# Early-fusion block on one core: patch pixels reordered on the host and split a step ahead, in place of reordering and transposing them on the chip

## The chip, the core and the metric

The kernel runs on one core of a Trainium2 chip. The metric is device time in microseconds (us), first to last instruction of one execution. The core has five engines that work side by side, each through its own list of instructions in order: TensorE (PE; its weight loads are listed as PEld), VectorE (DVE), ScalarE (ACT), GpSimd (POOL) and SyncE (SP, which here only issues DMA transfers). They wait for one another through semaphores.

## The reference

Inputs are 64 images `x` of 3 x 224 x 224 and 64 text blocks `txt` of 32 x 256, all float32.

```python
h = _L0_tok_ref(x, L0_tok_W_embed, L0_tok_b_embed, L0_tok_pos_embed)
h = jnp.concatenate([h, txt], axis=1)                       # 196 patches + 32 text rows = 228
h = h + _L0_attn_ref(_layernorm(h, axis=-1), Wq, Wk, Wv, Wo, bo)   # 16 heads of 16, causal
h = h + _L0_ffn_ref(_layernorm(h, axis=-1), w_up, w_down)   # ternary weights, gelu, RMS scaling
```

The part that the change touches is the patch embedding. Each image is cut into 14 x 14 patches of 16 x 16 pixels in 3 channels, and each patch of 768 numbers is multiplied by a 768 x 256 matrix:

```python
patches = raw_pixels.reshape(B, C, NP_SIDE, PATCH, NP_SIDE, PATCH)
patches = patches.transpose(0, 2, 4, 1, 3, 5).reshape(B, NUM_PATCHES, PATCH_DIM)
x = jnp.einsum('bnd,de->bne', patches, W_embed) + b_embed
```

## The kernel before, in words

**Pairs and steps.** Images are handled in pairs: 32 pairs, `NPAIR`. A step `t` of the program works on four pairs at once, in a software pipeline: the embedding, layer norm, queries and keys of pair `t` (flag `A`), the row maxima of the scores and the values of pair `t - 1` (`Bm`), the exponentials, weighted values and their division for pairs `t - 1` and `t - 2` (`Cc`), and the output projection and feed-forward part of pair `t - 3` (`Dd`). There are 33 steps and an `ending()`. From step 3 to step 31 all four are live.

**Rounds.** A step has six rounds, `k` = 0 to 5. Each engine has a hand-written `step` that says what it does in each round. In round `k` PE first computes `scores_rows(k)` (scores with a causal mask, from which DVE takes maxima, `maxima_unit`, `mx`) and later `scores_columns(k)` (from which ACT takes the exponential, `exponential`, `pr`). Both write the same four PSUM banks `score`: `scores_columns(k)` waits until DVE has read `scores_rows(k)`, and `scores_rows(k + 1)` waits until ACT has read `scores_columns(k)`. Between the two stands the other work of PE, in the three PSUM banks `dense`. Which piece of that work gets which bank is set by its place in the list `DENSE` (index modulo 3), and `emptied()` derives from `SEQUENCE` whom a piece has to wait for.

**The pixels before.** SP loads the pixels of a pair as rows (`load_pixels`, two halves `ph`: eight pixel rows of each patch, 84 x 1792 numbers), into `pix` and into a part of `sq`. ACT's `reorder` (line 697) copies each half into `patches`, a view of `g`, so that the 128 numbers of a patch and channel half stand together. PE's `pixels(pair, k)` (line 363, matmul at line 370) transposes them in six groups, 28 transposes in all, into `dense`. From there ACT's `pixels_hi` (line 709) takes a rounded copy `pT_hi`, and DVE's `pixels_lo` (line 999, instruction at line 1005) the remainder `pT_lo`, both for each group. PE's `embed(pair, m, ph)` (line 374) multiplies them in three passes (`three`: hi x hi, hi x lo, lo x hi), 9 matmuls for each half of the pixels and each half `m` of the 256 outputs, 36 in all.

**Other names.** `scale_of` (line 1102) is a chain of five small DVE instructions in round 1, between the two parts of `maxima_unit`. `collect` is the division of the weighted values (lines 1015 and 1018), `final` (line 1133) the last addition of the output, `lo_part("xt", ..)` (line 1009, `aT_lo`) the remainder of the transposed layer norm, which `queries_keys` on PE waits for in round 5, `low_sums` line 1251 (`accl`), `gelu_lo` line 1029 (`gl`). On POOL, `causal` (line 1329) masks the exponentials, `accumulate` (line 1341) adds squares, and line 1378 adds a bias row to `h`, four times a step. The order of DVE's rounds 4 and 5:

```python
if Cc and k == 4:
    collect(t - 2, 2)
...
if Dd and k == 5:
    final(t - 3, (hs + 1) % 4, 1)
if A and k == 5:
    lo_part("xt", 0, aT[0][:].bitcast(F32), aT[1], t)
    lo_part("xt", 1, aT[0][:].bitcast(F32), aT[1], t)
if Bm:
    maxima_unit(t - 1, k, (1,) if k == 1 else (0, 1))
```

Of the kernel before, what the change touches and what calls it, by code (L numbers as in the profile page):

```python
# [25 lines left out]
PROWS = 2 * C * NS  # L47
PCOLS = PATCH * SIDE
NFF = FF // 128
NXG = [(0, 5), (5, 10), (10, 14)]  # L50
# [15 lines left out]
DENSE = [("o", 0), ("o", 1), ("v", 0), ("pix", 0), ("pix", 1), ("pix", 2), ("pix", 3), ("pix", 4),  # L66
# [20 lines left out]
def build(nc, x, txt, w_embed, b_embed, pos, wqkvo, bo, w_upT, w_downT, out):  # L87
    with ExitStack() as ctx:
# [3 lines left out]
        def sem(name):  # L92
# [14 lines left out]

        pix = sb("pix", [PROWS, PCOLS // 2], F32)
        pT = [sb("pT_hi", [128, 2, 2 * C * NPATCH], F32R), sb("pT_lo", [128, 2, 2 * C * NPATCH], F32R)]
# [48 lines left out]
        pixel_halves = [pix[:], sq[0:PROWS].rearrange("p a b -> p (a b)")[:, 0:PCOLS // 2]]  # L158
# [17 lines left out]
        pe = {n: sem("pe_" + n) for n in ["pix", "emb", "ht", "xt", "qk", "v", "s", "st", "pv", "mt",  # L176
                                          "o", "x2t", "up", "ss", "dn", "init"]}

        a = {n: sem("a_" + n) for n in ["ro", "pix", "emb", "xt", "q", "v0", "exp", "raw", "km",
# [23 lines left out]
        released = {"pix": v["pix"], "emb": a["emb"], "ht": v["h"], "xt": v["xt"],  # L203
# [70 lines left out]
        def _(sp):  # L274
            xp = x.rearrange("b c (n q) w -> (b c n) (q w)", q=PATCH)
# [39 lines left out]
            def step(t, hs):  # L315
                if live(t) and t + 1 < NPAIR:

                    sp.wait_ge(a["ro"], count(2, t, 1))
                    load_pixels(t + 1, 0)
                if live(t):  # L320

                    if isinstance(t, int) and t == 2:
                        sp.wait_ge(v["tern"], 2)
                        apart(sp)
                    if began(t - 4):
                        sp.wait_ge(s_out, count(32, t - 4, 32))
                    sp.dma_start(h[RP1:R, hs, 2 * D:4 * D].rearrange("p (b d) -> p b d", b=2),
                                 txt[bass.ds(t * 2, 2)].rearrange("b r d -> r b d")).then_inc(s_txt, 16)
# [21 lines left out]
        def _(eng):  # L350
# [12 lines left out]
            def pixels(pair, k):  # L363
                eng.wait_ge(*emptied(pair, "pix", k))
                ps = bank_of("pix", k)
                ph, (n0, n1) = k // 3, NXG[k % 3]
                if k % 3 == 0:
                    eng.wait_ge(a["ro"], count(2, pair, ph + 1))
                for i, n in enumerate(range(n0, n1)):
                    last = nc.tensor.transpose(ps[:, i * PROWS:(i + 1) * PROWS],  # L370
                                               patches[:, ph, n], ident[0:PROWS, 0:PROWS])
                last.then_inc(pe["pix"], 1)

            def embed(pair, m, ph):

                if isinstance(pair, int) and pair == 0 and m == 0 and ph == 0:
                    eng.wait_ge(v["we"], 1)
                if ph == 0:
                    eng.wait_ge(*emptied(pair, "emb", m))
                eng.wait_ge(v["pix"], count(6, pair, 3 * ph + 3))  # L380
                o = bank_of("emb", m)[:, 0:TP].rearrange("p (b n) -> p b n", b=2)
                for c in range(C):
                    mov = [q[:, ph].rearrange("p (b c n) -> p b c n", b=2, c=C)[:, :, c] for q in pT]
                    stat = [w[:, 2 * c + ph, m * 128:m * 128 + 128] for w in we]
                    last = three(o, stat, mov, ph == 0 and c == 0, ph == 1 and c == 2)
                if ph == 1:
                    last.then_inc(pe["emb"], 1)
# [306 lines left out]
        def _(eng):  # L694
            act = nc.scalar.activation

            def reorder(pair, ph):

                eng.wait_ge(s_pix[ph], count(16, pair, 16))
                if ph == 0:  # L700
                    if began(pair - 4):
                        eng.wait_ge(pe["dn"], count(2, pair - 4, 2))
                    if began(pair - 1):
                        eng.wait_ge(pe["pix"], count(6, pair - 1, 6))
                act(patches[:, ph].rearrange("p n (q w) -> p q n w", q=8),
                    pixel_halves[ph].rearrange("p (q n w) -> p q n w", q=8, n=NS),
                    ACT.Copy).then_inc(a["ro"], 1)
# [111 lines left out]
            reorder(0, 0)  # L819
            eng.wait_ge(s_we, 16)  # L820
            act(we[0][:].rearrange("p a b -> p (a b)"), stage_e, ACT.Copy).then_inc(a["w"], 1)
            reorder(0, 1)

            def step(t, hs):
# [3 lines left out]
                for k in range(ROUNDS):  # L828
# [611 lines left out]
```

## Time and profile before

| | |
|---|---|
| median of 3 runs | 1922.11 us (1922.04 to 1923.74) |
| profiled execution, span from first to last instruction | 1923.1 us |
| PE busy | 1847.9 us, 96% of the span |
| DVE busy | 1573.7 us, 82% |
| ACT busy | 1310.0 us, 68% |
| POOL busy | 732.6 us, 38% |
| DMA, mean | 49 GB/s |
| mean granted TensorE clock | 0.986 of 2.4 GHz |

A busy time is the time in which an engine had an instruction under way. Of PE it says little about how near the engine is to its peak, since matmuls overlap. In a timeline the second number is the time from the start of a group to the end of its last instruction, so that one group can overlap the next by some hundredths of a microsecond. What counts is when a group starts.

### The profile page before, as it was taken

Reading aid. Unit: us, or ns where it says so; the run is one execution under the profiler, and the core shown is the slowest. Engines: PE = TensorE matmul, PEld = TensorE weight load, DVE = VectorE, ACT = ScalarE, POOL = GpSimd, SP = SyncE. Lnnn points to the kernel's source line nnn. Section 1 sums busy time; section 2 is a strip of 40 time slices with the busy share of each in tenths; the row PEclk is TensorE's granted clock in tenths of the full one; section 3 lists DMA queues with packets and bytes.
Section 4 is the critical chain, followed back from the end, with each engine's and each line's share of the span. In section 5 each row is a group of like instructions: output and inputs, shape, how many; then the busy total and the mean of one; then the engine's idle time right before and its main releaser. Section 6 shows DMA issues by size and latency. Waiting matters only on the chain.

```text
span 1923.1 us, 57163 instructions
## 1 busy us (share of the span) xinstructions
PE 1847.9 (96%) x24066; PEld 1553.9 (81%) x24066; DVE 1573.7 (82%) x2687; ACT 1310.0 (68%) x1920; POOL 732.6 (38%) x649
## 2 busy tenths in 40 slices
PE   5779999999999999999999999999999999999886
PEld 4668888888888888888888888888888888888765
DVE  4678888888888888888888888888888888888866
ACT  3447776676776677777677777667677767777643
POOL 1123433444333444333444343344433344434333
PEclk8899999999999999999999999999999999999988
DMA  5111112111112111112211111211111211111010
GB/s 143 30 45 33 54 54 57 53 39 45 44 53 58 53 52 40 35 52 58 56 54 39 34 54 53 57 53 43 43 41 53 58 52 55 40 33 41 29 36 25
DMA packets 66102, 93.54 MB, mean 49 GB/s; under 512 B 10082, under 2 KB 59718, under 8 KB 65592
## 3 DMA queue, kind: packets, MB, share of 16 engines
q1 hardware_dynamic: 65848, 89.90, 16.6%
q8 instruction: 191, 3.13, 0.7%
q14 instruction: 63, 0.52, 0.1%
HBM read 45.03 MB, written 14.94 MB: 31 GB/s over the span
## 4 chain that ended last, share of the span: by engine, by line
PE 89%; issue 3%; ACT 3%; DVE 3%; DMA 1%; POOL 1%; SPq 0%; POOLq 0%; ACTq 0%; DVEq 0%
PE dense L352 49%; PE score L352 23%; PE pvps L352 8%; PE dense L370 3%; PE dense L409 3%; PE dense L398 2%; PE dense L580 2%; ACT vp L784 1%; ACT pr L742 1%; DMA sq<-x 1%; DVE mx L1057 1%; POOL acc L1341 0%; ACT xn L791 0%; DVE pT_lo L1005 0%; DVE mx L1062 0%
## 5 line engine op out<-in xcount | busy, mean ns | idle before, releaser
L1329 POOL TENSOR_SCALAR_AFFINE_SELECT pr<-pr 114x1368 f32<-114x1368 f32 x190 | 253.0, 1332 | 514.6 <-ACT pr L742 514.5
L742 ACT ACTIVATE pr<-score 114x1824 f32<-114x1824 f32 x190 | 321.0, 1690 | 59.4 <-PE score L352 59.0
L1029 DVE TENSOR_TENSOR gl<-g 128x456 f16<-128x456 f32 x256 | 227.1, 935 | 19.8 <-ACT g L751 19.3
L1341 POOL TENSOR_TENSOR acc<-acc,sq 128x456 f32<-128x456 f32 x190 | 233.6, 1229 | 22.8
L1057 DVE TENSOR_REDUCE mx<-score 114x4 f32<-114x912 f32 x192 | 211.5, 1101 | 25.4 <-PE score L352 25.3
L352 PE MATMUL dense<-wdn,g 128*114 128x256 bf16 x992 | 228.5, 278 | 1.5 <-ACT g L751 1.1
L352 PE MATMUL dense<-wdn,gl 128*114 128x256 bf16 x992 | 223.2, 273 | 0.0
L352 PE MATMUL score<-qm,km 32*114 32x228 f32 (+1 forms) x4096 | 203.8, 324 | 15.9 <-DVE mx L1059 7.9
L352 PE MATMUL score<-km,qm 32*114 32x228 f32 (+1 forms) x4096 | 202.7, 323 | 7.0 <-ACT pr L742 7.0
L352 PEld LDWEIGHTS score<-qm,km 32*114 32x114 f32 x4096 | 156.9, 174 | 60.0 <-issue 50.7
L1015 DVE RECIPROCAL rs<-rs 128x228 f32<-128x228 f32 x128 | 200.4, 1565 | 4.4 <-DMA cxraw<-cxraw 4.4
L352 PEld LDWEIGHTS score<-km,qm 32*114 32x114 f32 x4096 | 155.9, 174 | 38.7 <-issue 16.0
L352 PE MATMUL pvps<-pr,vp 114*32 114x228 f32 x4048 | 174.7, 313 | 2.2 <-POOL pr L1329 1.7
L751 ACT ACTIVATE g<-dense 128x456 f32<-128x456 f32 x256 | 141.6, 553 | 26.0 <-PE dense L352 23.6
L352 PEld LDWEIGHTS pvps<-pr,vp 114*32 114x32 f32 x4048 | 110.2, 109 | 52.6 <-issue 6.3
L718 ACT ACTIVATE pT_hi<-dense 128x420 fp32r<-128x420 f32 (+1 forms) x192 | 90.9, 538 | 83.7 <-PE dense L370 83.4
L811 ACT ACTIVATE cxraw<-pvps 128x456 f32<-128x456 f32 x128 | 70.0, 547 | 111.3 <-PE pvps L352 111.2
L1005 DVE TENSOR_TENSOR pT_lo<-dense,pT_hi 128x420 fp32r<-128x420 f32 (+1 forms) x192 | 99.4, 559 | 55.5 <-ACT pT_hi L718 55.5
L352 PE MATMUL dense<-pT_hi,we_hi 128*128 128x392 f32 x384 | 141.4, 368 | 3.3 <-DVE pT_lo L1005 2.4
L1347 POOL TENSOR_TENSOR pw<-ve,exps 114x8 f32<-114x8 f32 x32 | 53.0, 1656 | 239.5 <-DVE ve L1245 239.5
L759 ACT ACTIVATE sq<-g 128x456 f32<-128x456 f32 x256 | 142.0, 582 | 3.2 <-POOL acc L1341 3.2
L352 PE MATMUL dense<-xT_hi,wup 128*128 128x456 f16 x512 | 141.5, 358 | 1.0 <-DVE xT_lo L1009 1.0
(145 smaller groups left out, 4540.6 us busy)
## 6 DMA issues: line engine op xcount, KB each, us to landing
pix<-x SPq DMA_DIRECT2D x32, 588.0 KB
sq<-x SPq DMA_DIRECT2D x32, 588.0 KB
rs<-cxraw SPq DMA_DIRECT2D x256, 57.0 KB, 2.0
cxraw<-cxraw SPq DMA_DIRECT2D x256, 57.0 KB, 2.0
out<-h SPq DMA_DIRECT2D x64, 228.0 KB
h<-txt SPq DMA_DIRECT2D x32, 64.0 KB, 4.7
km<-wqkvo SPq DMA_DIRECT2D x1, 1024.0 KB, 14.4
h<-w_upT SPq DMA_DIRECT2D x1, 1024.0 KB, 14.9
```

The lines of the kernel that those rows point to most:

```text
L352: return nc.tensor.matmul(*args, **kw)
L718: act(dst, src, ACT.Copy).then_inc(a["pix"], 1)
L742: act(probs(pair, q), score[0:R, :, 0:4 * R], ACT.Exp, scale=float(HD) ** -0.5).then_inc(a["exp"], 1)
L751: act(g[:, m], bank_of("up", m)[:, 0:T2], ACT.Gelu).then_inc(a["gelu"], 1)
L759: act(sq[:, m % 4], g[:, m], ACT.Square).then_inc(a["sq"], 1)
L811: act(raw[:, k % 2].rearrange("p y s -> p (y s)"), pvps[:, 0:T2], ACT.Copy).then_inc(a["raw"], 1)
L1005: tt(lo, src, hi, ALU.subtract).then_inc(v["pix"], 1)
L1015: nc.vector.reciprocal(rs[:, k % 2], rs[:, k % 2]).then_inc(v["rs"], 1)
L1029: tt(gl[:, m], g[:, m], hi_view(g[:, m]), ALU.subtract).then_inc(v["gl"], 1)
L1057: nc.vector.tensor_reduce(mx[:, m, 1, x:128:32], score[0:R, :, 0:2 * R], AX.X, ALU.max)
L1329: nc.gpsimd.affine_select(out=blocks, in_=blocks, compare_op=ALU.is_ge, fill=0.0, base=0, pattern=[[0, 4], [0, n], [1, R]], channel_multip ...
L1341: tt(acc[:], sq[:, 0] if m == 1 else acc[:], sq[:, m % 4], ALU.add).then_inc(p["acc"], 1)
```

## The change

The array `x` is laid out by `kernel()` on the host so that row `p` of a pair's block is one of the 128 positions in a half patch, and its 1176 columns are 2 images x 3 channels x 196 patches. A half then arrives in SBUF as the matmul wants it. On the chip:

- `reorder` on ACT, `pixels` on PE (28 transposes a step) and their semaphores are gone. `pix` and the use of `sq` and `g` for pixels are gone too. A new tile `xin` of 128 x 2 x 1176 holds both halves.
- `pixels_hi` and `pixels_lo` work on a whole half at a time, from `xin` in SBUF instead of from PSUM, and for the next pair: two ACT copies of 128 x 1176 in round 3 of step `t` for pair `t + 1`, and two DVE subtractions of 128 x 1176 in round 4. Before, there were six of each in rounds 0 and 1, for pair `t`.
- `embed` for the first half of the outputs is cut into three pieces of 6 matmuls: after `scores_columns` in round 0, after `scores_rows` in round 1, after `scores_columns` in round 1. Before, it was two pieces of 9, both in round 1. The second half of the outputs stays in round 2.
- Both halves of the next pair's pixels are loaded at the start of a step, each when `pixels_lo` of the pair before it is done. `DENSE` has 30 entries instead of 36.

```diff
-DENSE = [("o", 0), ("o", 1), ("v", 0), ("pix", 0), ("pix", 1), ("pix", 2), ("pix", 3), ("pix", 4),
-         ("emb", 0), ("pix", 5), ("x2t", 0), ("spare", 0), ("x2t", 1), ("up", 0), ("up", 1), ("up", 2), ("up", 3),
+DENSE = [("o", 0), ("o", 1), ("v", 0), ("emb", 0), ("x2t", 0), ("x2t", 1), ("spare", 0), ("up", 0), ("up", 1),
...
-        pix = sb("pix", [PROWS, PCOLS // 2], F32)
+        xin = sb("xin", [128, 2, XCOLS], F32)
...
             def load_pixels(pair, ph):
-                half = slice(ph * PCOLS // 2, (ph + 1) * PCOLS // 2)
-                sp.dma_start(pixel_halves[ph], xp[bass.ds(pair * PROWS, PROWS), half]).then_inc(s_pix[ph], 16)
+                if began(pair - 1):
+                    sp.wait_ge(v["pix"], count(2, pair - 1, ph + 1))
+                    apart(sp)
+                sp.dma_start(xin[:, ph], x[pair, :, ph]).then_inc(s_pix[ph], 16)
...
                     if A and k == 1:
-                        pixels(t, 3)
-                        pixels(t, 4)
-                        embed(t, 0, 0)
-                        pixels(t, 5)
+                        embed(t, 0, 2, 4)
...
                     if A and k == 0:
-                        pixels(t, 0)
-                        pixels(t, 1)
-                        pixels(t, 2)
+                        embed(t, 0, 0, 2)
                     if A and k == 1:
-                        embed(t, 0, 1)
+                        embed(t, 0, 4, 6)
...
-            def reorder(pair, ph):
...
+            def pixels_hi(pair, ph):
                 eng.wait_ge(s_pix[ph], count(16, pair, 16))
...
+                if ph == 0 and began(pair - 1):
+                    eng.wait_ge(pe["emb"], count(2, pair - 1, 2))
+                act(pT[0][:, ph], xin[:, ph], ACT.Copy).then_inc(a["pix"], 1)
...
+                    if following and k == 3:
+                        pixels_hi(t + 1, 0)
+                        pixels_hi(t + 1, 1)
...
+            def pixels_lo(pair, ph):
+                eng.wait_ge(a["pix"], count(2, pair, ph + 1))
+                tt(pT[1][:, ph], xin[:, ph], pT[0][:, ph].bitcast(F32), ALU.subtract).then_inc(v["pix"], 1)
...
+                    if A and t + 1 < NPAIR and k == 4:
+                        pixels_lo(t + 1, 0)
+                        pixels_lo(t + 1, 1)
...
+    pixels = np.asarray(x).reshape(NPAIR, 2, C, NS, 2, PATCH // 2, NS, PATCH).transpose(0, 5, 7, 4, 1, 2, 3, 6)
```

**PE in rounds 0 and 1.** From the masking matmuls that end `scores_rows(1)` to the transposes of `xn` at the end of round 1. Before:

```order
L352 MATMUL score<-cmask,idm 114x2x18 x4
L370 MATMUL dense<-ident,g 128x84 x10
L352 MATMUL dense<-pT_hi,we_hi 128x392
...
L352 MATMUL dense<-pT_lo,we_hi 128x392
L370 MATMUL dense<-ident,g 128x84 x4
L352 MATMUL pvps<-pr,vp 32x228 x4
L352 MATMUL pvps<-pr,vp 32x114 x4
L352 MATMUL pvps<-pr,vp 32x228 x4
L352 MATMUL pvps<-pr,vp 32x114 x4
L352 MATMUL score<-qm,km 114x228 x4
L352 MATMUL score<-qm,km 114x114 x8
```

And with the change:

```order
L321 MATMUL score<-cmask,idm 114x2x18 x4
L321 MATMUL dense<-pT_hi,we_hi 128x392
L321 MATMUL dense<-pT_hi,we_lo 128x392
L321 MATMUL dense<-pT_lo,we_hi 128x392
L321 MATMUL dense<-pT_hi,we_hi 128x392
L321 MATMUL dense<-pT_hi,we_lo 128x392
L321 MATMUL dense<-pT_lo,we_hi 128x392
L321 MATMUL pvps<-pr,vp 32x228 x4
L321 MATMUL pvps<-pr,vp 32x114 x4
L321 MATMUL pvps<-pr,vp 32x228 x4
L321 MATMUL pvps<-pr,vp 32x114 x4
L321 MATMUL score<-qm,km 114x228 x4
```

The 14 transposes and 9 embedding matmuls between `scores_rows(1)` and `scores_columns(1)` have become 6 embedding matmuls. The other 14 transposes, ahead of `scores_rows(1)`, have become 6 embedding matmuls as well.

**DVE from the end of round 4 into round 5.** `rs` and `cxraw` are `collect(t - 2, 2)`, `h` is `final`, `mx` is `maxima_unit(t - 1, 5)`. Before:

```order
L1015 RECIPROCAL rs<-rs 128x228
L1018 TENSOR_TENSOR cxraw<-cxraw,rs 128x228
L1133 SCALAR_TENSOR_TENSOR h<-dense,ssq,h 114x256 x2
L1009 TENSOR_TENSOR aT_lo<-dense,aT_hi 128x456 x2
L1057 TENSOR_REDUCE mx<-score 114x4
L1062 TENSOR_REDUCE mx<-score 114x8
```

And with the change (printed with what each row waits for):

```order
L939 RECIPROCAL rs<-rs 128x228 [waits s_cx0]
L942 TENSOR_TENSOR cxraw<-cxraw,rs 128x228 [waits v_rs]
L929 TENSOR_TENSOR pT_lo<-xin,pT_hi 128x1176 [waits a_pix] x2
L1057 SCALAR_TENSOR_TENSOR h<-dense,ssq,h 114x256 [waits pe_dn]
L1057 SCALAR_TENSOR_TENSOR h<-dense,ssq,h 114x256
L933 TENSOR_TENSOR aT_lo<-dense,aT_hi 128x456 [waits a_xt] x2
L981 TENSOR_REDUCE mx<-score 114x4 [waits pe_s]
L986 TENSOR_REDUCE mx<-score 114x8
```

Two subtractions of 128 x 1176 now stand ahead of `final`, of the two `aT_lo` and of the maxima of round 5.

## Rows read from the trace of the kernel before

**Rows 1.** Busy time by stretch: start:end length, PE, PEld, DVE, ACT, POOL, clock, DMA.

```profile
941.99:999.00 57.01, 56.94 (x754) 47.99 (x753) 48.34 (x84) 40.82 (x61) 22.94 (x21) 1.00 0.18 49
...
200.00:1800.00 1600.00, 1598.23 (x21115) 1346.94 (x21114) 1356.55 (x2328) 1145.35 (x1684) 643.02 (x561) 1.00 0.17 48
```

**Rows 2.** PE timeline, rounds 0 to 2 (start, length, group).

```profile
950.12 1.47 PE L370 MATMUL dense<-ident,g 84*128 84x84 f32 x14
951.52 1.04 PE L352 MATMUL score<-km,qm 32*114 32x228 f32 x16
...
952.73 0.94 PE L370 MATMUL dense<-ident,g 84*128 84x84 f32 x10
953.47 0.42 PE L352 MATMUL dense<-pT_hi,we_hi 128*128 128x392 f32 x1
...
955.17 0.46 PE L370 MATMUL dense<-ident,g 84*128 84x84 f32 x4
955.55 1.37 PE L352 MATMUL pvps<-pr,vp 114*32 114x228 f32 x32
956.86 1.05 PE L352 MATMUL score<-qm,km 32*114 32x228 f32 x24
...
960.43 1.05 PE L352 MATMUL score<-km,qm 32*114 32x228 f32 x24
```

**Rows 3.** DVE timeline, round 1.

```profile
952.94 1.10 DVE L1057 TENSOR_REDUCE mx<-score 114x4 f32<-114x912 f32 x1
953.96 0.60 DVE L1005 TENSOR_TENSOR pT_lo<-dense,pT_hi 128x420 fp32r<-128x420 f32 x1
954.47 0.15 DVE L1105 TENSOR_TENSOR rm<-pw 114x4 f32<-114x4 f32 x1
...
955.35 1.10 DVE L1059 TENSOR_REDUCE mx<-score 114x4 f32<-114x912 f32 x1
```

**Rows 4.** DVE and then PE timeline, rounds 4 and 5.

```profile
990.29 0.88 DVE L1133 SCALAR_TENSOR_TENSOR h<-dense,ssq,h 114x256 f32<-114x256 f32 x2
991.32 1.17 DVE L1009 TENSOR_TENSOR aT_lo<-dense,aT_hi 128x456 fp32r<-128x456 f32 x2 [0.16 <-ACT aT_hi L722]
...
993.43 1.10 DVE L1062 TENSOR_REDUCE mx<-score 114x8 f32<-114x912 f32 x1
...
994.96 1.04 PE L352 MATMUL score<-qm,km 32*114 32x228 f32 x16
```

**Rows 5.** Two lines (ns min/median/max) of the first microseconds; ACT timeline, round 4.

```profile
L821 ACT ACTIVATE we_hi<-km x1: 1482/1482/1482, 8.8 to 8.8; 128x1536 fp32r<-128x1536 f32 x1
...
L962 DVE TENSOR_TENSOR we_lo<-km,we_hi x1: 1747/1747/1747, 15.8 to 15.8; 128x1536 fp32r<-128x1536 f32 x1
...
983.77 2.08 ACT L791 ACTIVATE xn<-h,nb,rstd 114x256 f32<-114x256 f32 x4 [2.61 <-DVE nb L1098]
```

**Rows 6.** POOL timeline, rounds 4 and 5, then round 3.

```profile
990.35 1.42 POOL L1329 TENSOR_SCALAR_AFFINE_SELECT pr<-pr 114x1368 f32<-114x1368 f32 x1 [3.50 <-ACT pr L742]
991.73 2.82 POOL L1378 TENSOR_TENSOR h<-h,borow 114x256 f32<-114x256 f32 x4
...
981.29 1.80 POOL L1329 TENSOR_SCALAR_AFFINE_SELECT pr<-pr 114x1368 f32<-114x1368 f32 x1
```

**Rows 7.** DVE timeline, instructions with both inputs in SBUF, rounds 2 and 3.

```profile
967.46 4.27 DVE L1029 TENSOR_TENSOR gl<-g 128x456 f16<-128x456 f32 x3 [0.28 <-ACT g L751]
...
981.19 0.63 DVE L1023 TENSOR_TENSOR ct_lo<-cxraw,ct_hi 128x456 fp32r<-128x456 f32 x1 [0.95 <-ACT ct_hi L800]
981.74 1.84 DVE L1251 TENSOR_TENSOR accl<-acc 128x456 f16<-128x456 f32 x1
```

**Rows 8.** Stretches around two waits of PE near the end (columns as rows 1).

```profile
1846.29:1848.52 2.23, 0.00 (x1) 0.00 (x0) 2.17 (x3) 0.00 (x0) 0.14 (x1) 1.00 0.38 110
1848.70:1852.10 3.40, 3.40 (x25) 2.76 (x24) 1.65 (x2) 1.70 (x2) 0.00 (x0) 0.50 0.17 58
...
1824.80:1831.60 6.80, 6.01 (x60) 5.24 (x64) 5.40 (x7) 3.21 (x6) 5.46 (x5) 0.50 0.00 0
```

More of the change, by code:

```diff
@@ L46 @@
 TP = 2 * NPATCH
-PROWS = 2 * C * NS
-PCOLS = PATCH * SIDE
+XCOLS = 2 * C * NPATCH
 NFF = FF // 128
-NXG = [(0, 5), (5, 10), (10, 14)]
 VW = 2 * HD
@@ L106, in build @@
         tern = sb("tern", [128, 8], F32)
-        pix = sb("pix", [PROWS, PCOLS // 2], F32)
-        pT = [sb("pT_hi", [128, 2, 2 * C * NPATCH], F32R), sb("pT_lo", [128, 2, 2 * C * NPATCH], F32R)]
+        xin = sb("xin", [128, 2, XCOLS], F32)
+        pT = [sb("pT_hi", [128, 2, XCOLS], F32R), sb("pT_lo", [128, 2, XCOLS], F32R)]
         hT = sb("hT", [128, 2, TP], F32)
@@ L174, in build @@
         s_apart = sem("s_apart")
-        pe = {n: sem("pe_" + n) for n in ["pix", "emb", "ht", "xt", "qk", "v", "s", "st", "pv", "mt",
+        pe = {n: sem("pe_" + n) for n in ["emb", "ht", "xt", "qk", "v", "s", "st", "pv", "mt",
                                           "o", "x2t", "up", "ss", "dn", "init"]}
-        a = {n: sem("a_" + n) for n in ["ro", "pix", "emb", "xt", "q", "v0", "exp", "raw", "km",
+        a = {n: sem("a_" + n) for n in ["pix", "emb", "xt", "q", "v0", "exp", "raw", "km",
                                         "ct", "x2t", "gelu", "sq", "w", "xn", "xn2"]}
@@ L361, in _, with embed @@
             eng.wait_ge(p["w"], 7)
[L363 to L376, printed above, removed]
+            def embed(pair, m, first, behind):
+                if isinstance(pair, int) and pair == 0 and m == 0 and first == 0:
                     eng.wait_ge(v["we"], 1)
-                if ph == 0:
+                if first == 0:
                     eng.wait_ge(*emptied(pair, "emb", m))
-                eng.wait_ge(v["pix"], count(6, pair, 3 * ph + 3))
                 o = bank_of("emb", m)[:, 0:TP].rearrange("p (b n) -> p b n", b=2)
-                for c in range(C):
+                for piece in range(first, behind):
+                    ph, c = divmod(piece, C)
+                    if c == 0 and m == 0:
+                        eng.wait_ge(v["pix"], count(2, pair, ph + 1))
                     mov = [q[:, ph].rearrange("p (b c n) -> p b c n", b=2, c=C)[:, :, c] for q in pT]
                     stat = [w[:, 2 * c + ph, m * 128:m * 128 + 128] for w in we]
-                    last = three(o, stat, mov, ph == 0 and c == 0, ph == 1 and c == 2)
-                if ph == 1:
+                    last = three(o, stat, mov, piece == 0, piece == 2 * C - 1)
+                if behind == 2 * C:
                     last.then_inc(pe["emb"], 1)
@@ L817, in hidden_columns @@
                 act(hT[:, m], bank_of("emb", m)[:, 0:TP], ACT.Copy).then_inc(a["emb"], 1)
-            reorder(0, 0)
+            pixels_hi(0, 0)
             eng.wait_ge(s_we, 16)
             act(we[0][:].rearrange("p a b -> p (a b)"), stage_e, ACT.Copy).then_inc(a["w"], 1)
-            reorder(0, 1)
+            pixels_hi(0, 1)
             def step(t, hs):
@@ L893, in step @@
                         odd_keys(t, u, 1)
-                    if following and k == 5:
-                        reorder(t + 1, 0)
             def ending():
@@ L997, in ternary @@
                                                op0=ALU.is_gt, op1=ALU.subtract).then_inc(v["tern"], 1)
-            def pixels_lo(pair, k):
-                n0, n1 = NXG[k % 3]
-                eng.wait_ge(a["pix"], count(6, pair, k + 1))
-                src = bank_of("pix", k)[:, 0:(n1 - n0) * PROWS].rearrange("p (n r) -> p r n", r=PROWS)
-                hi, lo = [q[:, k // 3].rearrange("p (r n) -> p r n", n=NS)[:, :, n0:n1] for q in
-                          (pT[0][:].bitcast(F32), pT[1])]
-                tt(lo, src, hi, ALU.subtract).then_inc(v["pix"], 1)
+            def pixels_lo(pair, ph):
+                eng.wait_ge(a["pix"], count(2, pair, ph + 1))
+                tt(pT[1][:, ph], xin[:, ph], pT[0][:, ph].bitcast(F32), ALU.subtract).then_inc(v["pix"], 1)
             def lo_part(name, m, hi, lo, pair):
@@ L1144, in step @@
                         maxima_unit(t - 1, k, (0,))
-                    if A and k == 1:
-                        pixels_lo(t, 3)
                     if Dd and k == 1:
@@ L1181, in step @@
                         second_moments(t - 3)
-                    if A and k == 0:
+                    if t == 0 and k == 0:
                         pixels_lo(t, 0)
+                        embedding_weights()
                         pixels_lo(t, 1)
-                        pixels_lo(t, 2)
-                    if t == 0 and k == 0:
-                        embedding_weights()
                     if t == 2 and k == 0:
                         ternary(0, 1)
-                    if A and k == 1:
-                        pixels_lo(t, 4)
-                        pixels_lo(t, 5)
                     if Cc and k == 1:
```

56 lines of the change are left out of this document (12 added, 44 removed), and 2 rows, old and new, of the table DENSE.

## The prediction, before the changed kernel was run

> **What bounds the kernel now.** I read the busy times by stretch first. From 200 to 1800 us PE has an instruction under way for 1598.23 of 1600.00 us, at full clock, and one whole step lasts 57.01 us of which PE is busy 56.94 [rows 1]. So PE paces the program, and by the same row DVE (48.34) and ACT (40.82) have time left on average. The average is not what decides, though. PE and the other two take turns on the `score` banks twice a round, so I next read the timelines of PE and DVE side by side in rounds 0 and 1 [rows 2, 3], where the change takes work from PE, and in rounds 4 and 5 [rows 4], where it gives work to DVE. The question at both places is the same: how long after DVE's last maximum does PE start the `scores_columns` that needs it? In round 1 the second maximum starts at 955.35 and lasts 1.10, so it ends at 956.45, and PE starts at 956.86: 0.4 us. In round 5 it starts at 993.43, ends at 994.53, and PE starts at 994.96: 0.4 us again, and the only idle time of DVE just ahead of it is 0.16 us. PE never waits there, but nearly so.
>
> **What PE loses.** The 28 transposes take 951.52 - 950.12 = 1.40 us ahead of `scores_rows(1)`, 953.47 - 952.73 = 0.74 ahead of the embedding, and 955.55 - 955.17 = 0.38 behind it [rows 2]: 2.52 us. The embedding is the same 36 matmuls, in four groups and not three; I take 0.05 to 0.1 us for the extra switch. That is 2.45 us a step, and over 32 steps 78 us, if PE stays the pace.
>
> **What is late next, in round 1.** Nine embedding matmuls take 955.17 - 953.47 = 1.70, so six take 1.2. Ahead of `scores_rows(1)` 1.40 us of transposes become 1.2 us of embedding: it starts 0.2 earlier. Between it and `scores_columns(1)` the cover was 956.86 - 952.73 = 4.13 us. Now it is 1.2 for the embedding and 956.86 - 955.55 = 1.31 for the weighted values, 2.5 us. DVE needs, from its first maximum on, 953.96 - 952.94 = 1.02, then 0.88 for the `scale_of` chain (954.47 to 955.35), then 1.10 [rows 3]: 3.0 us, plus the 0.2 by which the first maximum starts behind the masks, plus 0.1 for the semaphore. Only `pT_lo` between them (0.51) is gone. So PE waits 3.3 - 2.5 = 0.8 us here, and `scores_columns(1)` starts 956.86 - 0.2 - 1.63 + 0.8, about 1.05 us earlier than now. Behind it three matmuls moved forward save 0.55 more; I allow 0.1 back for ACT's exponential. By `scores_rows(2)` PE has gained **1.5 us** of the 2.45. I see nothing in rounds 2 to 4 that adds or takes: ACT's and DVE's chains there start from PE's `up` and move with it.
>
> **ACT.** Two `reorder` copies and six `pT_hi` go, two copies of 128 x 1176 come. From the 128 x 1536 copy of 1482 ns [rows 5] one costs 1.15, the pair 2.3 us. They stand in front of `xn`, where ACT waits 2.61 us for DVE [rows 5]. Cost: nothing, with 0.3 us to spare.
>
> **DVE, rounds 4 and 5: the term that decides.** The two subtractions come ahead of `final`, which starts at 990.29 now [rows 4]. The 128 x 1536 subtraction took 1747 ns [rows 5], so one of 1176 columns takes 1.35 and the pair, alone, 2.6 us. But both their inputs are in SBUF, where today's `pT_lo` reads one from PSUM, and POOL is at work at that moment: the mask of round 4 from 990.35 for 1.42 us and the four bias additions from 991.73 for 2.82 [rows 6]. What that does is seen elsewhere. `ct_lo`, 456 columns, takes 0.63 with nothing in its way. `accl`, also 456 columns and both inputs in SBUF, takes 1.84 while POOL masks until 983.09, and ends 0.5 us after that; three `gl` of 456 columns take 4.27, or 1.42 each, while POOL adds [rows 7]. POOL is held up too: that mask takes 1.80 against 1.42 [rows 6], having started while `ct_lo` ran. So the two take turns, one whole instruction each.
>
> The Trainium skill ("SBUF — State Buffer", Who interferes with whom) says the same of a DVE instruction with two SBUF inputs and a GpSimd instruction that reads SBUF: whichever issues first holds the shared ports to its end, and the other stands still. By that rule alone the pair costs its own time plus one mask, as below; without it, by the busy shares of the two engines, the move would look free.
>
> Applied here: the first subtraction starts at about 990.2, just ahead of the mask, and takes 1.35; the waiting mask then takes 1.3 (1.80 less the 0.5 it waited, rows 6 and 7); the second subtraction follows with 1.2. DVE comes to `final` 3.8 us later. The ends of this price are 2.6 (no turns) and 5.2 (the slowing of the `gl` rows, 1.42/0.63 = 2.3 or a little more, kept up for POOL's whole 4.24 us). I take 3.8, since the rows show turns. If the mask gets in first by 0.1 us, a bias addition slips in between and it is about 4.5.
>
> Queued behind them on DVE are `final`, both `aT_lo` and both maxima of round 5. PE waits for the `aT_lo` in `queries_keys`, and for the second maximum in `scores_columns(5)`. From the 3.8 go the 0.16 of idle and the 0.4 of margin less 0.1: PE stands **3.3 us**, in two waits of about 1.5 with some matmuls between. Behind `scores_columns(5)` nothing gives this back, since PE is the pace again up to round 1 of the next step.
>
> **The clock.** PE's clock did not stay up after such waits. PE stood from 1846.29 to 1848.52, and in the stretch from 1848.70 to 1852.10 the granted clock was 0.50, so 1.2 GHz, with PE busy all of 3.40 us [rows 8]. Half of that is lost: **1.7 us**. Bounds: nothing, if two waits with work between them do not lower it, and 3.4 us, from the stretch of 6.80 us at 0.50 [rows 8].
>
> **Loads.** Both halves now leave SP behind the two stores and ahead of the text, which waits for the stores. They are needed in round 3 of the next step, some 40 us later. I cost them at nothing; if late, ACT would hold up `xn`.
>
> **Sum.** Per step: -1.5 + 3.3 + 1.7 = +3.5 us. Steps 3 to 30 have it whole: 28 x 3.5 = 98. Step 31 has the gain alone, -1.5. Steps 0 to 2 have PE waiting here and there, and the start is bound by loads and by `we`; I put -1 for the three. Together +95.5 on the profiled execution's span of 1923.1, so 2018.6; the median of the runs is 1.0 below that span. Forecast **2018 us**.
>
> **Rivals.**
> 1. *The clock mostly holds.* For it: the waits are split by 0.8 us of matmuls, neither is as long as 2.23. Against: together they are longer. Then -1.5 + 3.3 = +1.8 a step, +50 in all: 1971. Chance 0.2.
> 2. *The clock falls for 6.8 us a step.* For it: the second wait can fall into the first low stretch. +5.2 a step, 28 of them 146: 2067. Chance 0.14.
> 3. *No turns with POOL.* The pair takes 2.6, PE stands 2.6 - 0.45, about 2.1, and +0.6 a step without a fall of the clock: some 1938. For it: nothing in the rows but that no pair of just these two was timed. Chance 0.08.
> 4. *Faster: DVE's chain in rounds 4 and 5 has room that I don't see*, for example if DVE reached `collect` earlier because its maxima no longer stand behind `pT_lo`. It decides from 2.6 us of room before the maximum of round 5, or 3.8 with the turns. Then only the wait of round 1 is left, 32 x 1.5 = 48: 1874; with that gone too, 1844. Against: 0.16 us of idle time. Chance 0.09.
> 5. *The change does not do what it says*, because late loads or another wait take the place of all this: 0.04, anywhere.
>
> **Numbers.** The forecast has the remaining 0.45, from about 1990 to 2050 (the price of the pair between 3.3 and 4.5, that of the clock around 1.7). A range of 1950 to 2070 takes in the first two rivals and leaves out the others. Measurements of this kernel tell about 0.2% (4 us) from no change. Faster by more: 0.09 (rival 4). Within: 0.01, a coincidence between cases. Slower: 0.90.
>
> **What would show it.** In the profile after: no transposes of `g`; two subtractions of 128 x 1176 a step, the second far longer than 1.35 us, with the mask of round 4 in between; a wait of PE for `aT_lo` and one for the maximum at `scores_columns(5)`, 3.3 us together; a smaller one of 0.8 at `scores_columns(1)`; a clock of 0.5 after the former in most steps; steps of 60.5 us. Wrong it would be if the subtractions took 1.35 each, if PE did not wait in round 5, or if a step were shorter than 57.01.

## The result, and the profile after

The changed kernel took 2030.97 us (median of 4 runs, 2030.18 to 2031.43), the kernel before 1922.92 beside it (4 runs, 1922.04 to 1925.02): a ratio of 1.0561 [1.0546, 1.0575]. The forecast was 2018. The profiled execution spans 2028.1 us against 1923.1, so +105.0.

The same reading as before, in the same order. First the busy times by stretch (columns as in rows 1): one whole step, and the long middle of the run.

```profile
917.14:978.58 61.44, 57.73 (x725) 47.74 (x725) 49.22 (x80) 37.55 (x54) 25.13 (x21) 0.94 0.14 45
...
400.00:1700.00 1300.00, 1221.52 (x15345) 1010.23 (x15344) 1042.05 (x1673) 794.50 (x1144) 532.56 (x426) 0.94 0.14 45
```

A step lasts 61.44 us where it lasted 57.01 [rows 1]. Its PE has the 28 transposes fewer, yet is busy for 57.73 us, 0.8 more than before: that is the clock of 0.94. Another 3.71 us of the step it stands. Two waits hold nearly all of it (the waits of the stretch from 400 to 1700 us, 21 steps: line waited for, total, times, longest).

```profile
PE dense L321 <- DVE aT_lo L933: 63.6, 21, 3.9
PE score L321 <- DVE mx L983: 13.4, 21, 0.6
```

The first is 3.0 us a step, in round 5, the second 0.64, in round 1. Here is round 5 on the three engines, first DVE (start, length, group; in brackets the idle time and what ended it).

```profile
911.88 3.89 DVE L929 TENSOR_TENSOR pT_lo<-xin,pT_hi 128x1176 fp32r<-128x1176 f32 x2
915.69 0.86 DVE L1057 SCALAR_TENSOR_TENSOR h<-dense,ssq,h 114x256 f32<-114x256 f32 x2
916.47 1.15 DVE L933 TENSOR_TENSOR aT_lo<-dense,aT_hi 128x456 fp32r<-128x456 f32 x2
917.55 1.09 DVE L981 TENSOR_REDUCE mx<-score 114x4 f32<-114x912 f32 x1
918.57 1.09 DVE L986 TENSOR_REDUCE mx<-score 114x8 f32<-114x912 f32 x1
```

POOL at the same time:

```profile
912.15 2.38 POOL L1249 TENSOR_SCALAR_AFFINE_SELECT pr<-pr 114x1368 f32<-114x1368 f32 x1 [3.51 <-ACT pr L679]
914.50 3.92 POOL L1298 TENSOR_TENSOR h<-h,borow 114x256 f32<-114x256 f32 x4
```

And PE, from the masks that end `scores_rows(5)` to `scores_rows(0)` of the next step:

```profile
913.64 0.52 PE L321 MATMUL score<-cmask,idm 32*114 32x342 bf16 x16
917.14 0.75 PE L321 MATMUL dense<-aT_hi,wa_hi 128*128 128x456 f32 x1 [2.98 <-DVE aT_lo L933]
...
922.00 1.55 PE L321 MATMUL score<-qm,km 32*114 32x228 f32 x16
...
926.56 1.05 PE L321 MATMUL score<-km,qm 32*114 32x228 f32 x24
```

The kernel before, at the same two places (round 5 of the step in rows 1):

```profile
991.84 0.52 PE L352 MATMUL score<-cmask,idm 32*114 32x342 bf16 x16
992.28 0.47 PE L352 MATMUL dense<-aT_hi,wa_hi 128*128 128x456 f32 x1
```

The two subtractions take 3.89 us. The mask of round 4 began to wait just behind the first one's start and needed 2.38 us instead of 1.42 [rows 6]. `final` ended at 991.17, 0.7 ahead of the masks that end `scores_rows(5)` (991.84); now it ends at 916.55, 2.9 behind them, and with it all that stands behind it on DVE. PE stands 2.98 us at the head of `queries_keys`. Then the first matmul of `queries_keys` takes 0.75 us. From it to `scores_columns(5)` it is 922.00 - 917.14 = 4.86 us, before 994.96 - 992.28 = 2.68, and the 16 matmuls of `scores_columns(5)` that took 1.04 [rows 4] take 1.55. The windows show the clock.

```profile
914.16:917.14 2.98, 0.00 (x0) 0.00 (x0) 2.98 (x5) 0.00 (x0) 2.98 (x4) 0.85 0.19 57
...
916.50:923.30 6.80, 6.16 (x28) 4.88 (x28) 4.35 (x7) 1.58 (x3) 1.92 (x3) 0.51 0.67 222
...
923.60:926.56 2.96, 2.96 (x16) 2.54 (x16) 1.42 (x3) 2.89 (x5) 1.00 (x1) 1.00 0.00 0
```

The clock fell to 1.2 GHz (0.51) for 6.80 us, starting inside the wait, and was back at 2.4 GHz (1.00) from 923.60. Such a stretch returns every 61.4 us, 27 times, in steps 4 to 30; in step 3 it is shorter.

Rounds 0 and 1 are the part that gains.

```profile
937.05 0.45 PE L321 MATMUL dense<-pT_hi,we_hi 128*128 128x392 f32 x1
...
940.33 1.05 PE L321 MATMUL score<-qm,km 32*114 32x228 f32 x24 [0.64 <-DVE mx L983]
...
943.51 1.05 PE L321 MATMUL score<-km,qm 32*114 32x228 f32 x24
```

The embedding starts right behind the masks, the weighted values right behind the embedding, then PE waits 0.64 us for the second maximum.

**The step added up.** From `scores_rows(0)` to `scores_rows(2)`: 943.51 - 926.56 = 16.95 us, before 960.43 - 941.99 = 18.44 [rows 1, 2]: -1.49. Rounds 2 to 4 cost 0.16 more. From the last masks of round 5 to the first matmul of `queries_keys`: 917.14 - 913.64 = 3.50, before 992.28 - 991.84 = 0.44: +3.06. From there to `scores_rows(0)`: 926.56 - 917.14 = 9.42, before 999.00 - 992.28 = 6.72: +2.70, all of it the clock. Together +4.43, which is 61.44 - 57.01.

### The profile page after: what moved, and what is told of

The parts are those of the page before. It is cut to its first block, busy times and chain, and to the rows that moved or that the text cites. A ratio compares the mean times of both kernels' runs of the same rounds, so it can differ in the third digit from the quotient of the medians.

```text
span 2028.1 us, 54987 instructions
## 1 busy us (share of the span) xinstructions
PE 1855.7 (91%) x23170; PEld 1533.4 (76%) x23170; DVE 1594.8 (79%) x2559; ACT 1202.1 (59%) x1728; POOL 796.1 (39%) x649
## 4 chain that ended last, share of the span: by engine, by line
PE 66%; DVE 21%; issue 7%; ACT 2%; POOL 2%; DMA 1%; SPq 0%; DVEq 0%; POOLq 0%; ACTq 0%
PE dense L321 40%; PE score L321 18%; PE pvps L321 4%; DVE pT_lo L929 4%; DVE mx L981 3%; DVE mx L983 3%; DVE h L1057 2%; DVE rs L939 2%; DVE accl L1171 2%; PE dense L358 2%; PE dense L540 1%; POOL ssq L1273 1%; PE dense L369 1%; ACT ct_hi L737 1%; DVE aT_lo L933 1%
## 5 line engine op out<-in xcount | busy, mean ns | idle before, releaser
L1249 POOL TENSOR_SCALAR_AFFINE_SELECT pr<-pr 114x1368 f32<-114x1368 f32 x190 | 282.0, 1484 | 561.0 <-ACT pr L679 561.0
L321 PE MATMUL score<-qm,km 32*114 32x228 f32 (+1 forms) x4096 | 217.8, 340 | 33.3 <-DVE mx L983 25.2
L321 PEld LDWEIGHTS score<-qm,km 32*114 32x114 f32 x4096 | 168.7, 187 | 88.5 <-issue 76.4
L704 ACT ACTIVATE qm<-dense,pmask 128x456 f32<-128x456 f32 x128 | 75.1, 638 | 236.0 <-PE dense L321 235.7
L321 PE MATMUL dense<-aT_hi,wa_hi 128*128 128x456 f32 x256 | 126.9, 496 | 88.5 <-DVE aT_lo L933 88.5
L321 PEld LDWEIGHTS pvps<-pr,vp 114*32 114x32 f32 x4048 | 110.8, 110 | 57.5 <-issue 14.2
L321 PEld LDWEIGHTS dense<-aT_hi,wa_hi 128*128 128x128 f32 x256 | 63.0, 246 | 108.5 <-DVE aT_lo L933 88.6
L1017 DVE TENSOR_SCALAR km<-dense,pmask,minus 128x456 f32<-128x456 f32 x64 | 48.1, 752 | 122.4 <-PE dense L321 122.4
```

The lines of the kernel that those rows point to most:

```text
L321: return nc.tensor.matmul(*args, **kw)
L704: act(qm[:, par, u, m], bank_of("qk", 2 * m)[:, 0:T2], ACT.Copy, scale=pmask[:, par:par + 1]).then_inc(a["q"], 1)
L1249: nc.gpsimd.affine_select(out=blocks, in_=blocks, compare_op=ALU.is_ge, fill=0.0, base=0, pattern=[[0, 4], [0, n], [1, R]], channel_multip ...
```

## The experiments

All but the named edits is the changed kernel. Ratios are against the kernel before on the same chip.

**Is it POOL that makes the subtractions long?** `e1_pool_quiet` leaves out most of POOL's work in rounds 4 and 5: it masks only an 8-column corner in round 4, and adds the bias to 8 of 256 columns. `e10_bias_short` shortens only the bias, so the mask is whole.

```diff
-                blocks = probs(pair, gi)
-                                        pattern=[[0, 4], [0, n], [1, R]], channel_multiplier=-1).then_inc(p["mask"], 1)
+                    blocks, pattern = probs(pair, gi)[:, :, 0:8], [[0, 4], [1, 8]]
+                                        pattern=pattern, channel_multiplier=-1).then_inc(p["mask"], 1)
...
-                            tt(h[0:R, hs, j * D:j * D + D], h[0:R, hs, j * D:j * D + D], borow[:],
+                            tt(h[0:R, hs, j * D:j * D + 8], h[0:R, hs, j * D:j * D + 8], borow[:, 0:8],
```

> Left out: in round 4 of every step POOL masks only an 8-column corner of the exponentials, and adds the bias to 8 of 256 columns, so both take a fraction of their time; everything else as in the changed kernel. Theory (DVE and POOL take turns, instruction by instruction, where both read SBUF through two inputs): the two subtractions of 1176 columns take 2.7 us together instead of 3.89, and PE's wait ahead of the queries goes from 2.98 to about 1.8 us. If the clock still falls for 6.8 us a step, a step is about 60.2; if it no longer falls, about 57.5. Rival (the subtractions are slow in themselves at this size): 3.9 us as before, a step of 61.4.

Measured 1934.55 us, 1.006 [1.004, 1.008]. The DVE pair, POOL's mask, PE's wait, and the waits from 400 to 1700 us:

```profile
930.12 2.68 DVE L929 TENSOR_TENSOR pT_lo<-xin,pT_hi 128x1176 fp32r<-128x1176 f32 x2
...
930.39 1.20 POOL L1252 TENSOR_SCALAR_AFFINE_SELECT pr<-pr 114x32 f32<-114x32 f32 x1 [3.50 <-ACT pr L679]
...
934.18 0.47 PE L321 MATMUL dense<-aT_hi,wa_hi 128*128 128x456 f32 x1 [1.78 <-DVE aT_lo L933]
...
PE dense L321 <- DVE aT_lo L933: 41.4, 23, 2.2
```

The pair is back to 2.68, twice the single instruction, and PE's wait falls by 1.2, which is what the pair lost. The mask still begins to wait behind the first subtraction and still gets its turn, but a short one: it ends at 931.59, 0.09 behind that subtraction (930.12 and 1.38), so nearly all of its 1.20 us was waiting. In step 31, where no subtraction stands in the way, the same two kinds of instruction take 0.23, and 0.69 for four:

```profile
1800.30 0.23 POOL L1252 TENSOR_SCALAR_AFFINE_SELECT pr<-pr 114x32 f32<-114x32 f32 x1 [3.50 <-ACT pr L679]
1800.65 0.69 POOL L1301 TENSOR_TENSOR h<-h,borow 114x8 f32<-114x8 f32 x4
```

Most steps take 57.5 us; nine of the 28 from 3 to 30, in which a low clock of 3.4 us follows the wait, take 59.

> Left out: POOL adds the bias to 8 of 256 columns; its masks are whole, and the rest is the changed kernel's. Theory (whole instructions by turns): only the mask ever stands between the two subtractions, so they take 3.9 us together as in the changed kernel, PE waits 3.0 us, a step stays at 61.4. Rival (both are slowed as long as POOL is at work, in a share): with two thirds of POOL's work gone from behind them, the pair takes 3.3 us or less and a step is under 61.

Measured 2029.52 us, 1.055 [1.0531, 1.0569], as the changed kernel itself.

```profile
909.60 3.89 DVE L929 TENSOR_TENSOR pT_lo<-xin,pT_hi 128x1176 fp32r<-128x1176 f32 x2
...
912.22 1.80 POOL L1298 TENSOR_TENSOR h<-h,borow 114x8 f32<-114x8 f32 x4
```

So the amount of POOL work behind it does not decide (its bias additions fell from 3.92 to 1.80 us), but the length of the one mask that falls between the two subtractions. DVE loses most of that mask's 1.42 us [rows 6]: 3.89 - 2.68 = 1.21. So the turns that the forecast took from rows 6 and 7 are there. The rule of the Trainium skill ("SBUF — State Buffer", Who interferes with whom), that whichever of a DVE instruction with two SBUF inputs and a GpSimd instruction that reads SBUF issues first holds the shared ports to its end, agrees.

**What is the rest worth?** `e2_lo_short` subtracts only 8 of 1176 columns from pair 1 on.

```diff
-                tt(pT[1][:, ph], xin[:, ph], pT[0][:, ph].bitcast(F32), ALU.subtract).then_inc(v["pix"], 1)
+                w = XCOLS if pair == 0 else 8
+                tt(pT[1][:, ph, 0:w], xin[:, ph, 0:w], pT[0][:, ph, 0:w].bitcast(F32),
+                   ALU.subtract).then_inc(v["pix"], 1)
```

> Left out: from the second pair on, the two subtractions work on 8 of 1176 columns. Theory (they alone make PE wait in round 5, and that wait alone makes the clock fall): no wait ahead of the queries, clock 1.00 throughout, the wait of 0.64 at the scores of round 1 stays, a step of 55.5 to 55.7, in all about 1865. Rival (something else of the change also holds round 5, such as the ACT copies or the loads): a step of 57 or more.

Measured 1867.6 us, 0.9712 [0.9693, 0.9732], steps of 55.6 us, no wait in round 5 and no low clock between 126 and 1754 us. All the loss hangs on the length of the pair, in that place. The wait of round 1 stays:

```profile
920.05 1.05 PE L321 MATMUL score<-qm,km 32*114 32x228 f32 x24 [0.64 <-DVE mx L985]
```

**Is the clock an effect of PE's standing?** `e3_fill` gives PE needless work in steps 3 to 30: 15 matmuls of 128 x 392 into a bank whose content nobody reads any more, ahead of `queries_keys(t, 0)`. What is computed stays.

```diff
+                    if 3 <= t <= NPAIR - 2 and k == 5:
+                        eng.wait_ge(a["raw"], count(4, t - 2, 4))
+                        eng.wait_ge(a["pix"], count(2, t + 1, 1))
+                        for _ in range(15):
+                            mm(pvps[:, 0:TP], we[0][:, 0, 0:128], pT[0][:, 0, 0:TP], start=True, stop=True,
+                               skip_group_check=True)
```

> Added: 15 needless matmuls of 128x392 (2.7 us at full clock) just ahead of the queries of pair t, where PE waits 2.98 us in the changed kernel; their result is overwritten. Theory (the low clock comes of PE standing still, and costs 2.7 of the 4.43 us a step): PE works through what was a wait, the clock stays at 1.00, and a step falls from 61.44 to 58.7, in all about 1950 to 1955, although PE does more. Rival (the 12 matmuls behind the wait are slow for another reason, such as the 1.2 MB of loads that run then): they stay at 0.38 us apart, a step of 61.4 or more.

Measured 1954.58 us (1951.48 to 1955.89), 1.0162 [1.0147, 1.0177].

```profile
942.30 0.52 PE L321 MATMUL score<-cmask,idm 32*114 32x342 bf16 x16
942.75 2.94 PE L321 MATMUL pvps<-pT_hi,we_hi 128*128 128x392 f32 x15
945.81 0.47 PE L321 MATMUL dense<-aT_hi,wa_hi 128*128 128x456 f32 x1
...
948.49 1.04 PE L321 MATMUL score<-qm,km 32*114 32x228 f32 x16
952.54 1.05 PE L321 MATMUL score<-km,qm 32*114 32x228 f32 x24
...
945.20:952.00 6.80, 6.68 (x43) 5.33 (x42) 5.76 (x8) 3.78 (x5) 2.03 (x4) 1.00 0.67 220
400.00:1700.00 1300.00, 1281.05 (x16372) 1068.93 (x16368) 1087.81 (x1753) 824.98 (x1196) 554.78 (x443) 1.00 0.15 47
```

`queries_keys` starts 945.81 - 942.30 = 3.51 us after the masks, just as in the changed kernel (3.50), so the needless work lies wholly in the wait. From there to `scores_rows(0)` it is 952.54 - 945.81 = 6.73 us, the 6.72 of before. The clock is at 1.00 through 1300 us, and 76 us of the 108 are gone, at 2.7 us a step. The pixel loads run in this stretch here too (220 GB/s, where the low stretch of the changed kernel had 222), so they don't slow PE.

**Where could the subtractions stand?** `e4_lo_end5` moves both to the end of round 5, behind `context_lo`.

```diff
-                    if A and t + 1 < NPAIR and k == 4:
+                    if A and t + 1 < NPAIR and k == 5:
                         pixels_lo(t + 1, 0)
                         pixels_lo(t + 1, 1)
```

> Both subtractions moved from the end of round 4 to the end of round 5, behind ct_lo; the output is the reference's. Theory (only what stands ahead of aT_lo makes PE wait; the maxima of round 0 have some 2 us to spare): no wait ahead of the queries, clock 1.00. DVE comes 2.1 us later to the second moments of round 0, POOL's power and its mask of round 0 follow, and PE waits up to 1.6 us for that mask ahead of the weighted values of round 1: a step of 56.0 to 57.0, in all 1875 to 1905. Rival (DVE is short of time wherever the subtractions stand): a new wait of 2 us or more in round 0 or 1, a step over 57.

Measured 1927.49 us, 1.0025 [1.0015, 1.0035]: my theory of 1875 to 1905 missed. Most steps take 57.22, and six of the 28 from 3 to 30, in which the clock falls for 3.4 us, take 58.5. POOL, DVE and PE's longest wait from 400 to 1700 us:

```profile
946.23 1.65 POOL L1267 TENSOR_TENSOR pw<-ve,exps 114x8 f32<-114x8 f32 x1 [10.01 <-DVE ve L1165]
947.84 1.42 POOL L1249 TENSOR_SCALAR_AFFINE_SELECT pr<-pr 114x1368 f32<-114x1368 f32 x1
...
947.91 1.36 DVE L1029 TENSOR_TENSOR rm<-pw 114x4 f32<-114x4 f32 x1
...
PE pvps L321 <- POOL pr L1249: 30.9, 23, 1.7
```

POOL's power stands ahead of its mask of round 0 and waits for `ve`, which now comes later on DVE. So the mask is late and PE waits for it. And `rm`, a product of 4 columns that takes 0.15 us [rows 3], takes 1.36, because the mask got the turn just before it. `e5_end5_swap` has POOL do that mask first.

```diff
-                    if Dd and k == 0:
-                        variance_powers(t - 3)
...
                         causal(pair, gi)
+                    if Dd and k == 0:
+                        variance_powers(t - 3)
```

> As the run before with both subtractions at the end of round 5, and besides POOL does the mask of round 0 ahead of the variance power instead of behind it. The output is the reference's. Theory (in the run before, PE waited 1.7 us for that mask, and DVE's four-column product of scale_of was held 1.36 us by it): both waits go, the one of 0.6 us at the scores of round 1 stays, and a step falls from 57.2 to 55.9; in all about 1885. Rival (POOL's power, now behind the mask, is late for scale_of and the maximum behind it): the wait at the scores of round 1 grows to 1.5 us or more and a step stays above 56.7.

Measured 1884.55 us, 0.9801 [0.9787, 0.9814]; a step of 56.01. `rm` is short again, and only PE's wait in round 1 is left:

```profile
927.68 0.16 DVE L1029 TENSOR_TENSOR rm<-pw 114x4 f32<-114x4 f32 x1
...
PE score L321 <- DVE mx L983: 18.2, 23, 1.1
```

**Can more cover in round 1 close that wait?** Three edits of the pieces: 1, 3 and 2 groups of three matmuls on top of e5 (`e6_pieces_1_3_2`), none, 3 and 3 on top of e5 (`e7_pieces_0_3_3`), and 1, 3, 2 with the shortened subtractions of e2 in their old place (`e8_short_1_3_2`, which leaves out the same columns).

```diff
-                        embed(t, 0, 2, 4)
+                        embed(t, 0, 1, 4)
...
-                        embed(t, 0, 0, 2)
+                        embed(t, 0, 0, 1)
```

> As the first, with the three pieces of the embedding cut 1, 3, 2 (3, 9 and 6 matmuls) instead of 2, 2, 2. The output is the reference's. Theory (round 1 is bound by DVE: masks, first maximum, scale_of, second maximum, 3.3 us, and PE's cover there is only 2.5): the scores of rows start 0.55 us earlier and the wait behind them shrinks from 0.6 to 0.1 or 0.2; a step of 55.3 to 55.4, in all about 1868. Rival (ACT's exponential of round 0 holds the earlier start, or that of round 1 the next): the same time as the first kernel of this call.

Measured 1884.7 us, 0.9807 [0.9793, 0.982]: no gain over e5, where I had expected 1868.

```profile
927.27 1.65 POOL L1267 TENSOR_TENSOR pw<-ve,exps 114x8 f32<-114x8 f32 x1 [0.21 <-DVE ve L1165]
...
928.95 0.16 DVE L1029 TENSOR_TENSOR rm<-pw 114x4 f32<-114x4 f32 x1 [0.57 <-POOL pw L1267]
...
931.08 1.05 PE L321 MATMUL score<-qm,km 32*114 32x228 f32 x24 [0.76 <-DVE mx L983]
```

PE's matmuls can't cover it here: DVE, shifted by the pair, and POOL's power are a chain that is itself the bound in rounds 0 and 1. That is read from the trace; how far POOL's mask just ahead of the power holds it too, e9 below shows.

> As the first, with the embedding in two pieces of 9 matmuls, both in round 1, as it stood before the change. The output is the reference's. Theory: nothing but the values then covers the exponential of round 0, so PE waits some 0.4 us at the scores of round 1's rows, but the cover behind them is 3.0 us against a need of 3.3; a step of 55.6, 0.3 less than with 2, 2, 2, in all about 1875. Rival (three pieces are what saves the time): slower than the first kernel of this call.

Measured 1896.88 us, 0.9866 [0.9852, 0.9879]; expected 1875. Two pieces are worse than three: PE waits 25.0 us in 23 steps for the maximum, where it was 18.2.

> Left out: from the second pair on, the subtractions of round 4 work on 8 of 1176 columns, as in the earlier run, and the pieces are cut 1, 3, 2. It says how far the cut alone goes when nothing else holds. Theory: a step of 55.0 against 55.6 with 2, 2, 2; in all about 1850. Rival: no change, 1867.

Measured 1853.58 us, 0.9639 [0.9622, 0.9657], steps of 55.15. Without the pair on DVE the same pieces do close the wait (7 short ones are left in 1300 us). So the wait of round 1 has two limits: the cover on PE, and the load of DVE behind it.

**The best full version.** `e9_split5` puts the first subtraction ahead of the second keys of round 5, the other behind `context_lo`, with POOL's mask first and pieces of 1, 3, 2. It computes all of the reference.

```diff
-                    if A and t + 1 < NPAIR and k == 4:
-                        pixels_lo(t + 1, 0)
-                        pixels_lo(t + 1, 1)
...
+                    if A and t + 1 < NPAIR and k == 5:
+                        pixels_lo(t + 1, 0)
...
+                    if A and t + 1 < NPAIR and k == 5:
+                        pixels_lo(t + 1, 1)
```

> The first subtraction stands ahead of the keys' second instruction of round 5, where DVE was idle for 0.99 us, the second behind ct_lo; POOL's order and the pieces 1, 3, 2 as in the earlier run of 1884.7. The output is the reference's. Theory (there, the chain of DVE from round 5 to POOL's power of round 0 held a step at 56.0): this chain gets up to 1 us shorter, less what POOL's mask of round 5 takes by turns (0.5 us), and a step falls to 55.5 or 55.6; in all 1870 to 1876. Rival (the delayed keys or the turns eat it): 1884 or more.

Measured 1876.91 us (1876.46 to 1878.01), 0.9757 [0.9744, 0.9771]: faster than both kernels, by 2.4% and 7.6%. One step, and PE's last wait of any size:

```profile
903.39:959.33 55.94, 54.94 (x725) 45.66 (x726) 48.94 (x80) 37.31 (x54) 23.55 (x21) 1.00 0.15 49
...
PE score L321 <- DVE mx L983: 21.9, 23, 1.0
```

A step of 55.94 hardly improves on e5's 56.01, where I had expected 55.5 to 55.6. POOL and DVE around the power show what seems to take the gain:

```profile
918.68 1.42 POOL L1250 TENSOR_SCALAR_AFFINE_SELECT pr<-pr 114x1368 f32<-114x1368 f32 x1 [7.80 <-ACT pr L679]
920.27 1.65 POOL L1268 TENSOR_TENSOR pw<-ve,exps 114x8 f32<-114x8 f32 x1 [0.17 <-DVE ve L1166]
...
919.09 1.03 DVE L1165 TENSOR_SCALAR ve<-mv 114x4 f32<-114x4 f32 x1
```

DVE now comes to `ve` early enough to meet POOL's mask of round 0 under way, and an instruction of 4 columns that took 0.17 in e5 takes 1.03 and ends with the mask, at 920.1. The power stands behind that mask in POOL's new order, so it starts 0.17 behind the mask's end here and 0.20 behind it in e5: an earlier DVE can't bring it forward. No run moves the mask, so this is read from the traces and not shown by an edit.

The run is 7.6 us shorter than e5's. In the profiled executions the span is 8.1 shorter: 4.1 of it are there by the end of step 2, 2.7 come in steps 3 to 30, and 1.3 behind them. Why the first steps gain was not separated.

## Why the prediction was right, and where it missed

By the step the forecast was +3.5 us (-1.5, +3.3, +1.7) and the measured +4.43 (-1.49, +3.06, +2.70, and 0.16 in rounds 2 to 4, where it had seen nothing).

- **PE's gain in rounds 0 and 1.** Forecast 1.5 us a step by `scores_rows(2)`, measured 1.49. The wait at `scores_columns(1)` was 0.64, forecast 0.8.
- **ACT's copies** cost nothing, as said: ahead of `xn` ACT still waits 0.47 us for DVE, forecast 0.3.

```profile
905.57 2.08 ACT L728 ACTIVATE xn<-h,nb,rstd 114x256 f32<-114x256 f32 x4 [0.47 <-DVE nb L1022]
```

- **The pair on DVE.** Forecast 3.8 with turns, measured 3.89, and e1 and e10 show that the turn is the mask's. Bounds of 2.6 and 5.2: the lower one is e1's 2.68.
- **PE's wait.** Its size was right, 3.06 us more for a forecast of 3.3. Its form was not: "in two waits of about 1.5 with some matmuls between" became one of 2.98. The step that failed is where PE waits first. I let the `aT_hi` matmuls of `queries_keys` run ahead of the wait. But the first of them writes the `dense` bank in which the first transposes of `xn` still lie (`xt` 0 and `qk` 1 are 23rd and 26th in `DENSE`, counted from 0, and share a bank), and DVE's first `aT_lo` is what releases it. So all of `queries_keys` stood. When it was through, at 922.00, the maxima had been ready since 919.66, and `scores_columns(5)` waited for nothing. At full clock it would have been the same: in e3 `queries_keys` takes 2.68 us, and from 917.14 that is 919.82.
- **The clock.** Forecast 1.7 us a step from a low stretch of 3.4, measured 2.70, from one of 6.80. This is the term that was mis-sized. That it follows from the point before, one long wait and not two, is argued, since no run splits the wait. Rival 2 had the length (6.8) right and the price (3.4) too high. 0.64 of the stretch lay in the wait itself, and in the other 6.16 us half the clock did not double the time: `queries_keys` took 4.86 for 2.68, 1.8 times, and `scores_columns(5)` 1.55 for 1.04. e3 shows that the standing is the cause.
- **Steps 0 to 2.** Forecast -1 us, measured -14.4: the last transposes of steps 1 and 2, those of `mx`, start at 91.25 and 143.28 us before, at 80.57 and 128.85 after. The first embedding could start much earlier, since no reordering and no transposes stand ahead of it. Before and after, first matmul of the embedding and first transposes of `xn`:

```profile
17.57 0.69 PE L352 MATMUL dense<-pT_hi,we_hi 128*128 128x392 f32 x1 [0.92 <-DVE we_lo L962]
37.56 1.78 PE L409 MATMUL dense<-ident,xn 114*128 114x114 f32 x8 [6.66 <-ACT xn L791]
```

```profile
9.79 0.67 PE L321 MATMUL dense<-pT_hi,we_hi 128*128 128x392 f32 x1 [9.79 <-DVE we_lo L890]
29.29 1.78 PE L369 MATMUL dense<-ident,xn 114*128 114x114 f32 x8 [8.64 <-ACT xn L728]
```

That is 8.3 us in step 0. By the end of step 1 it is 10.7, by the end of step 2 14.4, and no run separates what gives these other 6.
- **Loads** cost nothing, as forecast. e3 has them in the same place at full speed.
- **Sum.** -14.4 by the end of step 2. The same transposes at the end of step 30 start at 1739.7 before and at 1847.6 after, 107.9 later, so steps 3 to 30 cost 122.3 (forecast 98), which is 3.2 for step 3 and 4.41 for each of the other 27. The span ends 105.0 later, so step 31 and the end gain 2.9 (forecast 1.5). The two misses, +24.3 of the steps and -13.4 of the start, partly cancelled, and it is luck that 2018 stood so near to 2031: without the start it would have been some 23 us off in the span, and not 9.5. The other 3.5 us between 2018 and 2031 are that the forecast put the median below the profiled span, where it came out 2.9 above.

## What to carry to other kernels

Moving work from the engine that paces to one with free time on average pays only where that engine's next result isn't due: here the change cost 5.6% with its two subtractions in round 4, and gained 2.4% with them divided over round 5, POOL's order swapped and the embedding cut 1, 3, 2. Before such a move, follow the waiting engine's first instruction to the bank or buffer that it overwrites, not only to the data that it reads, and look at what GpSimd has queued at that moment. A standing TensorE can cost its wait and the clock behind it: here a wait of 3 us cost nearly 6.

## What the runs showed of the hardware

- Two DVE subtractions of 128 x 1176 with both inputs in SBUF take 2.68 us back to back and 3.89 when a GpSimd mask is waiting: GpSimd gets its turn between them although DVE's second instruction is ready. Behind a mask under way, a DVE product of 4 columns took 1.36 us for 0.16 (e4), and an addition of a constant to 4 columns, with one input in SBUF, 1.03 for 0.17 (e9).
- A GpSimd instruction that waits for DVE shows its wait as busy time. A mask of 114 x 32 took 1.20 us behind a subtraction and 0.23 alone (e1), where one of 114 x 1368 takes 1.42 [rows 6]; a bias addition of 8 columns took 0.69 / 4 = 0.17 alone, one of 256 columns 0.7 [rows 6].
- Waits of 2.98 us a step were followed by 6.8 us at 1.2 GHz in 27 of 28 steps, waits of 1.78 (e1) by 3.4 us in nine of 28, waits of 0.64 (e2) by none. In e1 the wait was the same 1.78 in the steps without a fall, so its length alone does not decide; what else does was not tried.
- Half the clock cost less than double the time: the 12 matmuls of `queries_keys` took 4.86 us for 2.68.
- Filling a wait of 3 us with matmuls whose result nobody reads made the changed kernel 76 us faster (e3), still 1.6% over the one before.
